# Keys stored once at full width and split into two parts by GpSimd after loading

## The diff under test

The keys are stored once, in full fp32. A pair's load reads each key row three times into neighbouring rows (3d, 3d+1, 3d+2 of 48 in a head), into one of two new raw buffers, whose two rows of ones are set once by GpSimd. GpSimd then writes the matmul's operand in two instructions over 128 x 4096: raw times a mask column (1 in the rows that are to hold a low part, else 0), rounded to fp32r, and raw minus that product. The first pair's split is done by VectorE at the end of the projections; the second pair's raw keys are loaded during the projections too. The queries' rows are stored in the matching order. The values' load of a group of two pairs is issued with the odd pair, behind its keys and queries. VectorE no longer subtracts key parts in the projections, and `load` of the pairs is unrolled.

```diff
+def load_keys(sp, raw, p, k_dram, s_raw):
     for h in range(2):
-        at = 64 * h
-        for first, part in ((0, 0), (DH, 1), (2 * DH + 2, 0)):
-            sp.dma_start(k[at + first:at + first + DH, :].bitcast(F32), k_parts[part, bass.ds(2 * p + h, 1)]).then_inc(s_kq, 16)
+        at = 64 * h + 2
+        sp.dma_start(raw[at:at + 3 * DH, :], k_dram[bass.ds(2 * p + h, 1)].rearrange("n d s -> (n d) s").unsqueeze(1)
+                     .broadcast_to([DH, 3, S])).then_inc(s_raw, 16)
...
-            for c in range(FC):
-                sp.dma_start(kd[n // 8, :, :, c, bass.ds((n % 8) * KB, 2 * KB)],
-                             parts[:, half, :, c].rearrange("p s n t -> p s (n t)").bitcast(F32)).then_inc(s_store[half], 16)
+            sp.dma_start(kd[n // 8, :, :, bass.ds((n % 8) * KB, 2 * KB)],
+                         keys[:, half].rearrange("p c n t -> p c (n t)")).then_inc(s_store[half], 16)
...
+            load_keys(sp, first_pairs.raw[0], 0, k_dram, first_pairs.s_raw[0])
+            load_queries(sp, first_pairs.q, 0, q_parts, first_pairs.s_q)
+            load_keys(sp, first_pairs.raw[1], 1, k_dram, first_pairs.s_raw[1])
...
             queries["scales"](g)
+            for n in range(2):
+                g.memset(first_pairs.raw[n][:], 1.0).then_inc(s_blank, 1)
...
-                for c in range(FC):
-                    v.wait_ge(s_hi, 2 * n + c + 1)
-                    v.tensor_tensor(parts[:, r // 2, 1, c, p], keys_bank(n, r, c), parts[:, r // 2, 0, c, p].bitcast(F32),
-                                    ALU.subtract).then_inc(s_low, 1)
...
+            v.wait_ge(first_pairs.s_raw[0], 16 * 2)
+            v.tensor_scalar(first_pairs.k[:], first_pairs.raw[0][:], split_rows[:], None, ALU.mult).then_inc(s_high, 1)
+            v.wait_ge(s_high, 1)
+            v.tensor_tensor(first_pairs.k[:], first_pairs.raw[0][:], first_pairs.k[:].bitcast(F32),
+                            ALU.subtract).then_inc(first_pairs.s_split, 1)
...
-            def load(i, b):
-                p = BUFS * i + b
+            def load(p):
+                b = p % BUFS
+                if p > 1:
+                    if p == 2:
+                        sp.wait_ge(s_split0, 1)
+                    wait(sp, s["split"], p - 2)
+                    load_keys(sp, k_raw[p % 2], p, k_dram, s_raw[p % 2])
                 wait(sp, s["s_ready"], UNITS * (p - BUFS + 1))
-                load_pair(sp, k_st[b], q_st[b], p, k_parts, q_parts, s_kq[b])
-                if b % 2 == 0:
-                    wait(sp, s["pv"], UNITS * (p - BUFS + 2))
+                load_queries(sp, q_st[b], p, q_parts, s_q[b])
+                if b % 2 == 1 and p > 1:
+                    wait(sp, s["pv"], UNITS * (p - BUFS + 1))
...
         def _(g):
+            def split(p):
+                k, raw = k_st[p % BUFS], k_raw[p % 2]
+                g.wait_ge(s_raw[p % 2], 32 * (p // 2 + 1))
+                wait(g, s["s_ready"], UNITS * (p - BUFS + 1))
+                g.tensor_scalar(k[:], raw[:], split_rows[:], None, ALU.mult).then_inc(s["masked"], 1)
+                g.wait_ge(s["masked"], p)
+                g.tensor_tensor(k[:], raw[:], k[:].bitcast(F32), ALU.subtract).then_inc(s["split"], 1)
+            for p in range(1, PAIRS_ALL):
+                split(p)
...
-                    pe.wait_ge(s_kq[b], 16 * KQ_DMAS * (i + r // BUFS + 1) + 32)
+                    pe.wait_ge(s["split"] if p else s_split0, p or 1)
+                    pe.wait_ge(s_q[b], 32 * (p // BUFS + 1))
```

More of the change, by code:

```diff
@@ L56 @@
 @dataclass
-class FirstPair:
+class FirstPairs:
     k: object
+    raw: list
     q: object
     v: object
-    s_kq: object
+    s_raw: list
+    s_q: object
     s_vl: object
+    s_split: object
 @dataclass
@@ L70, with load_queries @@
     s_values: list
-def load_pair(sp, k, q, p, k_parts, q_parts, s_kq):
+def load_keys(sp, raw, p, k_dram, s_raw):
     for h in range(2):
-        at = 64 * h
-        for first, part in ((0, 0), (DH, 1), (2 * DH + 2, 0)):
-            sp.dma_start(k[at + first:at + first + DH, :].bitcast(F32), k_parts[part, bass.ds(2 * p + h, 1)]).then_inc(s_kq, 16)
-        sp.dma_start(q[at:at + QROWS, :].bitcast(F32), q_parts[bass.ds(2 * p + h, 1)]).then_inc(s_kq, 16)
+        at = 64 * h + 2
+        sp.dma_start(raw[at:at + 3 * DH, :], k_dram[bass.ds(2 * p + h, 1)].rearrange("n d s -> (n d) s").unsqueeze(1)
+                     .broadcast_to([DH, 3, S])).then_inc(s_raw, 16)
+def load_queries(sp, q, p, q_parts, s_q):
+    for h in range(2):
+        sp.dma_start(q[64 * h:64 * h + QROWS, :].bitcast(F32), q_parts[bass.ds(2 * p + h, 1)]).then_inc(s_q, 16)
 def wait(engine, semaphore, value):
@@ L133, in build_program @@
         s_wo = sem("wo_load")
-        k_parts = dram("k_parts", (2, NH, DH, S), F32)
+        k_dram = dram("k_dram", (NH, DH, S), F32)
         q_parts = dram("q_parts", (NH, QROWS, T), F32)
@@ L140, in build_program, with sb @@
         with ExitStack() as early:
[L143 to L150, removed]
+            def sb(name, shape, dt):
+                return early.enter_context(nc.sbuf_tensor(name, shape, dt))
+            split_rows = sb("split_rows", [P, 1], F32)
+            first_pairs = FirstPairs(sb("k_st0", [P, S], F32R), [sb(f"k_raw{n}", [P, S], F32) for n in range(2)],
+                                     sb("q_st0", [P, T], F32R), sb("v_st0", [P, NC, VG, VW], F32),
+                                     [sem(f"xa_raw{n}") for n in range(2)], sem("xa_q0"), sem("xa_vl0"), sem("xa_split0"))
+            stores = Stores(sb("keys", [P, 2, FC, 2, KB], F32), sb("vals", [P, 2, H // VG, 8, VG * VW], F32),
+                            [sem(f"pc_store{n}") for n in range(2)], [sem(f"pc_vstore{n}") for n in range(2)])
             project_inputs(nc, a, psum, x_sb, ident, identb, ones_row, neg_half, stats, mv, ve, rstd, xn, xnT, q_parts,
-                           k_parts, v_heads, first_pair, stores)
-            cross_attention(nc, a, psum, x_sb, ident, k_parts, q_parts, v_heads, first_pair, stores, o_all, wo, bo, s_wo)
+                           k_dram, v_heads, split_rows, first_pairs, stores)
+            cross_attention(nc, a, psum, x_sb, ident, k_dram, q_parts, v_heads, split_rows, first_pairs, stores, o_all, wo, bo,
+                            s_wo)
         norm_scratch = (neg_half, stats, mv, ve, rstd)
@@ L193, in norm_in_steps, with project_queries @@
     return scale, copy, pe
-def project_queries(nc, life, a, psum, x_sb, ident, identb, ones_row, neg_half, stats, mv, ve, rstd, xn, xnT, q_parts):
+def project_queries(nc, life, a, psum, x_sb, ident, identb, ones_row, neg_half, stats, mv, ve, rstd, xn, xnT, zeros, q_parts):
     def sb(name, shape, dt):
@@ L208, in project_queries @@
     parts = sb("parts", [P, 2, 4, 512], F32R)
-    zeros = sb("q_zeros", [NH, 2 * T], F32R)
     s_load, s_const, s_turned, s_q, s_full = (sem(n) for n in ("pq_load", "pq_const", "pq_turned", "pq_q", "pq_full"))
@@ L224, in store @@
         sp.wait_ge(s_const, 2)
-        sp.dma_start(q_parts[:, 2 * DH:2 * DH + 2, :], zeros[:].bitcast(F32).rearrange("n (r t) -> n r t", r=2)).then_inc(s_store, 16)
+        sp.dma_start(q_parts[:, 0:2, :], zeros.rearrange("n (r t) -> n r t", r=2)).then_inc(s_store, 16)
         sp.wait_ge(s_hi, 4)
         sp.wait_ge(s_low, 4)
-        for first, part in ((0, 0), (DH, 0), (2 * DH + 2, 1)):
+        for j, part in enumerate((0, 0, 1)):
             for c in range(FC):
                 for b in range(B):
-                    dst = q_parts.rearrange("(b c h) r t -> b c h r t", b=B, c=FC)[b, c, :, first:first + DH, :]
+                    dst = q_parts[:, 2:, :].rearrange("(b c h) (d j) t -> b c j h d t", b=B, c=FC, j=3)[b, c, j]
                     src = parts[:, part, 2 * c + b // 2, (b % 2) * T:(b % 2) * T + T]
@@ L237, in constants @@
         g.memset(ones_row[:], 1.0)
-        g.memset(zeros[:].bitcast(F32), 0.0).then_inc(s_const, 1)
+        g.memset(zeros, 0.0).then_inc(s_const, 1)
     def scales(g):
@@ L288, in project_queries, with project_inputs @@
     return steps, s_full, s_store
-def project_inputs(nc, a, psum, x_sb, ident, identb, ones_row, neg_half, stats, mv, ve, rstd, xn, xnT, q_parts, k_parts,
-                   v_heads, first_pair, stores):
+def project_inputs(nc, a, psum, x_sb, ident, identb, ones_row, neg_half, stats, mv, ve, rstd, xn, xnT, q_parts, k_dram,
+                   v_heads, split_rows, first_pairs, stores):
     with ExitStack() as life:
@@ L320, in project_inputs @@
         ones = sb("kv_ones", [R2 + 2, 2, KB], F32)
-        parts, vals, s_store, s_vstore = stores.keys, stores.values, stores.s_keys, stores.s_values
+        keys, vals, s_store, s_vstore = stores.keys, stores.values, stores.s_keys, stores.s_values
         s_w, s_ones, s_wh, s_wp, s_lead, s_lo = (sem("pc_" + n) for n in ("w", "ones", "wh", "wp", "lead", "lo"))
         s_ctx = [sem(f"pc_ctx{r}") for r in range(2)]
-        s_k, s_v, s_hi, s_low, s_vals = (sem("pc_" + n) for n in ("k", "v", "hi", "low", "vals"))
```

(101 more changed lines are left out.)

## What the kernel has to compute

```python
q = (query @ Wq + bq).reshape(B, Nq, H, D).transpose(0, 2, 1, 3)
k = (key_value @ Wk + bk).reshape(B, Nkv, H, D).transpose(0, 2, 1, 3)
v = (key_value @ Wv + bv).reshape(B, Nkv, H, D).transpose(0, 2, 1, 3)
attn = jnp.einsum('bhqd,bhkd->bhqk', q, k) * scale
attn = jax.nn.softmax(jnp.clip(attn, -CLAMP, CLAMP), axis=-1)
x = jnp.einsum('bhqk,bhkd->bqhd', attn, v).reshape(B, Nq, Cq)
return x @ Wo + bo
```

## Where the time went without the edit

| | before |
|---|---|
| time, median of 3 | 1582.59 us (1574.08 to 1593.42) |
| the profiled execution | 1581.28 us, span 1579.5 us |
| TensorE busy (matmuls) | 1424.8 us, 90% |
| VectorE busy | 1127.2 us, 71% |
| ScalarE busy | 793.1 us, 50% |
| GpSimd busy | 75.5 us, 5% |
| DMA, main queue | 174.74 MB, 48.6% of 16 engines' span |
| maxima, `L813`, VectorE | 512 instructions, 616.1 us, mean 1221 ns |
| stores of keys | 32 of 1024 KB |
| loads of keys | 192 of 256 KB |

### One profiled run, no edit

How to read it: one execution, slowest core, us unless ns; L and a number is a source line. 1 busy time by engine, 2 the same in 40 slices (tenths; PEclk the granted TensorE clock), 3 DMA queues, 4 the chain that set the end, 5 groups by cost and what they waited for, 6 DMA issues and landing times. The chain is left out here.

```text
span 1579.5 us, 31369 instructions
## 1 busy us (share of the span) xinstructions
PE 1424.8 (90%) x12136; PEld 925.1 (59%) x12136; DVE 1127.2 (71%) x1785; ACT 793.1 (50%) x1081; POOL 75.5 (5%) x65
## 2 busy tenths in 40 slices
PE   6799567988999999989999999977988999999999
PEld 4688453444444444434444444444766999999998
DVE  7677458877898898878778979355757466655554
ACT  2344223766777777767667767802751122222221
POOL 3222100100000000000000000021000000000000
PEclk9899876989999999999899989988997999999999
DMA  5899999556575577655565643017313011011100
GB/s 194 286 392 378 288 325 138 95 67 106 88 106 96 65 115 113 101 87 91 67 107 94 102 77 39 2 49 207 96 47 108 28 54 54 29 52 53 53 0 27
DMA packets 73774, 176.64 MB, mean 112 GB/s; under 512 B 11854, under 2 KB 43610, under 8 KB 68522
## 3 DMA queue, kind: packets, MB, share of 16 engines
q1 hardware_dynamic: 73346, 174.74, 48.6%
q10 hardware_dynamic: 308, 0.26, 0.1%
HBM read 111.61 MB, written 62.00 MB: 110 GB/s over the span
## 5 line engine op out<-in xcount | busy, mean ns | idle before, releaser
L813 DVE TENSOR_REDUCE mx<-psum 128x2 f32<-128x1024 f32 x512 | 616.1, 1221 | 108.8 <-PE psum L676 101.3
L771 ACT ACTIVATE probs<-psum 128x1024 f32<-128x1024 f32 x512 | 524.3, 1025 | 209.0 <-PE psum L699 206.8
L716 PE MATMUL psum<-probs,v_st 128*17 128x256 f32 x4096 | 340.1, 397 | 2.8 <-ACT probs L771 2.5
L699 PEld LDWEIGHTS psum<-q_st,k_st 50*128 50x128 f32 x2048 | 158.5, 191 | 257.0 <-issue 152.2
L699 PE MATMUL psum<-q_st,k_st 50*128 50x256 f32 x2048 | 267.0, 339 | 26.0 <-issue 16.6
L676 PE MATMUL psum<-k_st,q_st 50*128 50x512 f32 x1024 | 238.9, 461 | 39.6 <-issue 14.6
L1470 ACT ACTIVATE hid<-psum,b_cur 128x512 f32<-128x512 f32 x128 | 88.3, 690 | 251.9 <-PE psum L1438 234.9
L1450 PEld LDWEIGHTS psum<-w_parts,hid_parts 128*128 128x128 f32 x1536 | 185.4, 192 | 0.6
L1450 PE MATMUL psum<-w_parts,hid_parts 128*128 128x256 f32 x1536 | 185.6, 283 | 0.0
L1438 PE MATMUL psum<-x_parts,w_parts 128*128 128x512 f32 x768 | 180.7, 397 | 0.0
L1438 PEld LDWEIGHTS psum<-x_parts,w_parts 128*128 128x128 f32 x768 | 146.7, 192 | 30.9 <-issue 0.3
(11 more groups left out here) (161 smaller groups left out, 1377.6 us busy)
## 6 DMA issues: line engine op xcount, KB each, us to landing
k_st<-k_parts SPq DMA_DIRECT2D x192, 256.0 KB
k_parts<-kparts SPq DMA_DIRECT2D x32, 1024.0 KB, 8.2
v_heads<-vals SPq DMA_DIRECT2D x16, 1088.0 KB, 12.3
v_st<-v_heads SPq DMA_DIRECT2D x16, 1088.0 KB, 6.2
w<-in_e_w SPq DMA_DIRECT2D x16, 1024.0 KB, 5.1
ctx_a<-in_ctxT SPq DMA_DIRECT2D x16, 512.0 KB, 5.8
ctx_b<-in_ctxT SPq DMA_DIRECT2D x16, 256.0 KB, 8.3
q_st<-q_parts SPq DMA_DIRECT2D x64, 50.0 KB
```

The lines of the kernel that those rows point to most:

```text
L699: mm = pe.matmul(psum[:, s_banks(jj) + h, k * T:k * T + T], k_st[b][rows, c * P:c * P + P], q_st[b][rows, :], start=True, stop=True)
L716: mm = pe.matmul(psum[at:at + VW, PV_BANK + of[1] % 2, 0:T], v_st[b // 2][:, c, 2 * (b % 2) + h, :], probs[:, u % RING, h, k * T:k * T + T ...
L771: act.activation(probs[:, u % RING], psum[:, s_banks(jj):s_banks(jj) + 2, :], ACT.Exp).then_inc(s["exp"], 1)
L813: v.tensor_reduce(mx[:, r % 2, jj, :], psum[:, m_banks(jj):m_banks(jj) + 2, :], AX.X, ALU.max).then_inc(s["m_read"], 1)
```

## Timing with the edit

The kernel now needs 3.2% more time.

The changed kernel took 1632.12 us (median of 4 runs, 1622.68 to 1645.05) against 1581.22 us before on the same chips: ratio 1.0319, 95% interval 1.0214 to 1.0424. It is slower by about 51 us. The profiled execution took 1645.05 us, with a span of 1643.3 us.

A forecast was written before the change was run, and what follows sets the result against it. It took DMA to bound the projections, and TensorE and VectorE, both nearly full, the pairs. 1582 - 42 (projections) + 80 (chain waits) = about 1620 us; predicted 1618 us, range 1541 to 1655.

The forecast's parts named there:

- The wait that it named: Pairs: VectorE instructions of the maxima's chain wait until GpSimd's long instruction ends, 2.6 us or more a pair, 80 us in all.
- the gain that it set against it: Projections: storing keys once halves 33.5 MB of stores, so blocks end near 175 us instead of 222; gain about 42 us.
- two subtractions of the chain with two operands from SBUF: Pairs, chain of the maxima: these VectorE instructions, 0.15 us each, were to wait 4 us on average when meeting GpSimd.
- a loss of 80 us: Pairs: waits of VectorE's chain for GpSimd, 2.6 us or more a pair over 31 pairs, with little slack.
- by chance, at 64% of moments: Pairs: GpSimd busy 14.5 of 22.5 us, so a chain instruction that meets it waits 4 us on average.
- the masking at 4.5 us: Pairs, GpSimd's split: masking put a little over a fill of that size, 3.73 us; with the subtraction 14.5 of 22.5 us.
- the good stretch's pace: Projections: a block in 5.0 us at 30 matmuls a block, assumed for the 30 blocks behind 24 us.
- The fall to 21.32 us of TensorE at 184 us: Projections: TensorE's busy time falls from 37.76 of 40 us at 104 us, read as DMA being the limit.
- The strongest way to the other side: Pairs: GpSimd's instructions fall between chains or don't block small ones, leaving 1543 us; faster by over 1% had 0.32.

## Afterwards

### Why the prediction was right

The prediction was 1618 us, range 1541 to 1655, and slower as the likeliest; 1632 us were measured. The wait that it named is the cause and its price came out near; the gain that it set against it did not come.

**What made the kernel slower is that small VectorE instructions wait for GpSimd's long ones.** The chain between the maxima of a pair and its transposed scores has instructions that write 128 x 4 elements, 0.15 to 0.19 us each. GpSimd's split of the next keys, 19.5 us in two instructions, was still running when the chain came, and the chain's first instruction behind its opening reduction stood until GpSimd's had ended: 2464 ns in the mean instead of 169, and in each of the 28 pairs where they met it ended 0.02 to 0.03 us behind GpSimd's. With the split started right behind a chain, so that it ends ahead of the next, the same kernel took 1573.93 us instead of 1632.12; with the split cut to 8 columns, 1571.29 us; and the kernel before with such instructions added on unused data took 1645.92 us instead of 1579.75. The first two show that the collision is the cause, and the third that it needs neither the new keys nor the new loads.

That one instruction waits for the other's end was read by the prediction from the projections before, where a VectorE cast took 1160 ns beside GpSimd and its twin 412 ns. It expected the wait in two subtractions of the chain with two operands from SBUF; a pair has one such subtraction and one comparison, and what waited in nearly all pairs is the clamp ahead of them, which has one. The Trainium skill (SBUF — State Buffer, Who interferes with whom) says the same of a VectorE tensor_scalar in its two-port mode, or of a VectorE instruction with two SBUF inputs, beside a GpSimd instruction that reads SBUF: the second blocks until the first has ended. These traces agree on the wait: 623.80 us for the end of GpSimd's instruction and 623.82 us for that of the waiting one. The mode in which the clamp ran no trace shows.

**That the total came so near is in part luck.** The prediction added a gain of 42 us and a loss of 80 us, 38 us in all (its 1543 us without the loss is 1582 - 42 = 1540). Between the profiled executions the time to the end of the pairs grew by 54.9 us: 2.7 us were gained up to the pairs' start, 13.6 us were lost in the first period, the waits cost 68.0 us behind it (the stage took 815.3 us, and 747.3 us with the split moved), and 24.0 us were gained that the prediction didn't name (747.3 against 771.3 us before). So the loss was sized well and the gain was not, and another gain came in its place. The sizes are those of single executions: in a second one, of 1628.25 us, with one more wait in the program that changed nothing, the stage took 800.4 us, which makes 53 us of the 68.

**The loss comes from a loop and not from chance.** The prediction let the chain meet GpSimd by chance, at 64% of moments, for 4 us each time: 2.6 us a pair, 80 us in all. It had put the masking at 4.5 us, where 10.6 were measured. Measured are 73.5 us in the chain's first instruction, and 10.1 us in its next two (13.5 and 6.7 us busy, where they had 4.9 and 5.2), nearly all of that in the first period. A split starts when its buffer comes free, with the last transposed scores of an earlier pair, 5.0 to 7.4 us behind the end of a chain's wait in nearly all pairs; it lasts 19.6 us; and the next chain's wait ends with it. Chain, scores, split and chain form a loop, and the loop sets the period: 7.35 + 19.64 = 27.0 us from 596.8 to 623.8 us, where the same stretch of the kernel before had 22.5 (636.73 - 614.21; its periods take 22.5 to 30.8 us). Of the 32 first instructions of a chain 27 took 2.2 to 2.9 us, that of the first pair 6.73 us, and four took 0.17 us as before. A start right behind the chain breaks the loop: the chain's period is then 22.7 to 23.0 us in most pairs.

**The wait is passed on to TensorE.** VectorE stands, then TensorE waits for VectorE's next maxima and stands, and the granted clock falls from 2.4 towards 1.2 GHz. Windows of the changed kernel behind one such wait, and in the good part of the next period:

```profile
596.00:601.00 5.00, 3.33 (x28) 1.58 (x20) 4.53 (x7) 1.72 (x2) 0.81 (x1) 0.69 0.01 2
601.00:606.00 5.00, 5.00 (x50) 2.13 (x46) 2.67 (x4) 3.15 (x5) 1.84 (x1) 0.62 0.08 24
...
```
```profile
606.00:621.00 15.00, 14.48 (x156) 6.66 (x148) 13.56 (x15) 11.44 (x13) 14.92 (x2) 1.00 0.70 106
```

In the first of these windows TensorE was busy 3.33 of 5 us, and in the next 5 us it is fully busy at a clock of 0.62. With the split moved, the chain's first instructions took 66.6 us less (78.9 to 12.3 us) and the stage 68.0 us less, or 53 against the second execution: the wait is paid about once, and no price beyond it is shown.

**The step that failed is the projections' gain of 42 us.** The prediction took DMA for the limit and let all blocks run at the good stretch's pace. At the first maxima 2.7 us were left. The start of GpSimd's subtraction in each block gives the pace: 21 blocks took 109.0 us before (63.30 to 172.33 us) and 100.0 us after (71.90 to 171.94 us), 5.2 and 4.8 us a block, with TensorE fully busy after. That is a gain of 9 us, and two terms ate it all. One is the filling of the raw buffers, which stands ahead of the second block on GpSimd:

```profile
18.50 6.97 POOL L459 MEMSET k_raw<- 128x4096 f32 x2
25.43 1.31 POOL L454 TENSOR_TENSOR x_lo<-ctx_a,x_hi 128x512 fp32r<-128x512 f32 x1
```

That block's subtraction began at 18.64 us before, and over the next blocks the kernel is 6.3 to 8.6 us late. The other is the wait for the last context blocks, which sits behind the first pairs' keys and values in the queue:

```profile
171.94 1.29 POOL L454 TENSOR_TENSOR x_lo<-ctx_a,x_hi 128x512 fp32r<-128x512 f32 x1 [3.44 <-DVE x_hi L539]
198.67 1.55 POOL L454 TENSOR_TENSOR x_lo<-ctx_a,x_hi 128x512 fp32r<-128x512 f32 x1 [25.44 <-DVE x_hi L539]
```

It is 25.44 us now, with the second pair's keys, and was 21.86 us before:

```profile
195.47 1.55 POOL L448 TENSOR_TENSOR x_lo<-ctx_a,x_hi 128x512 fp32r<-128x512 f32 x1 [21.86 <-DVE x_hi L531]
```

So the projections themselves end 3.1 us later than before (ScalarE's last copy of values starts at 222.14 us, at 219.07 before). The 2.7 us come from the small load that the next stage needs first, for which ScalarE waits less; the row before, then the row after:

```profile
230.11 0.43 ACT L762 COPY pick<-pick 64x17 f32<-64x17 f32 x2 [10.39 <-DMA pick<-in_pick]
```
```profile
227.39 0.43 ACT L780 COPY pick<-pick 64x17 f32<-64x17 f32 x2 [4.60 <-DMA pick<-in_pick]
```

The fall to 21.32 us of TensorE at 184 us, which the prediction put down to the stores, was the wait for the last context blocks. With the first pairs' loads issued last the projections ended 22 us earlier, and the next stage then waited 24.70 us for its small load behind them, so the kernel took 1625.25 us, not told apart from 1632.12.

**The strongest way to the other side** named in the prediction, that the long instructions fall between the chains and 1543 us are left, is what the moved split made true, but without the 42 us: 1573.93 us. Two further parts are visible there. The first period still loses its time: in the timeline the splits of the first pairs run back to back over the first chain (no run tried it without them):

```profile
247.16 6.73 DVE L843 TENSOR_SCALAR neg_m<-raw_m 128x4 f32<-128x4 f32 x1
252.07 1.83 DVE L844 TENSOR_SCALAR m_parts<-raw_m 128x4 fp32r<-128x4 f32 x1
252.14 1.76 DVE L831 TENSOR_REDUCE mx<-psum 128x2 f32<-128x1024 f32 x1
254.02 8.76 DVE L852 TENSOR_TENSOR m_parts<-neg_m,m_parts 128x4 fp32r<-128x4 f32 x1
```

These are of the changed kernel; the period from this chain to the next is 39.7 us, with the moved split 37.1 us, and 26.0 us before. And the stage behind it is 24 us shorter than before the change (747.3 against 771.3 us): before, nine of its periods took 25 to 31 us, with the moved split three do, and with the split on 8 columns five. Each count is of one execution. In some of the nine TensorE stands up to 5.9 us with nothing in the profile to wait for. What that is was not tried, so the cause of these 24 us stays open.

### What to carry to other kernels

Work put on an idle engine is free only if it can't hold up the busy ones: before long GpSimd instructions go beside VectorE, look for VectorE's smallest instructions on the critical chain (here clamps and two-operand ones waited, reductions did not), and place the long ones between two of them by an event of that chain. A buffer that comes free at a fixed point of the period, plus a long instruction, plus a chain that waits for it, is a loop that sets the period, even if each engine has time to spare (19.5 us of work in a period of 22.5). And before a gain is summed up by the rate of a good stretch, see what ends the wait in the bad one: here a load behind other loads in one queue, which fewer bytes elsewhere don't shorten.

### What the runs showed of the hardware

GpSimd's masking, with one tensor operand and one scalar for each partition, took longer than its subtraction of two tensors: 10.6 against 8.9 us for 128 x 4096, where the prediction had put 4.5 us. VectorE did the same two instructions for the first pair in 2.35 and 4.42 us. With 8 columns GpSimd's took 0.31 and 0.20 us, so a column costs (10.615 - 0.307) / 4088 us = 2.5 ns and 2.1 ns; its fill of 128 x 4352 took 3.73 us, 0.86 ns a column. The Trainium skill (GPSIMD Engine Reference, When to use GPSIMD) has two-input operations about twice as slow as on VectorE, which agrees (8.93 to 4.42 us), and those with one input at roughly line rate, which this one, at 10.6 to 2.35 us, does not.

What waited is told apart by its kind and not by its size. Of VectorE's 512 reductions of the scores in PSUM, beside GpSimd, all but one took 1.21 to 1.23 us; the one of 1.76 us stood right behind an instruction that waited. The chain's own reduction, from SBUF, took 0.19 us each time, though 29 of 32 started while a GpSimd instruction ran. The clamp right behind it, 128 x 4, waited for GpSimd's end in all 28 pairs where the two met.
